# Attention of the next image interleaved with this image's, and shorter gathers in the last tile of deformable sampling

**Trace summary.** One profiled execution on the slowest core, in us unless ns is written; L12 is line 12 of the kernel. 1 busy time (PEld: TensorE's weight loads), 2 busy tenths in 40 slices (PEclk: granted clock), 3 DMA queues, 4 the chain that ended last, 5 costly groups with the idle time before them and its releaser, 6 DMA issues. The chain is left out here.

```text
span 10609.9 us, 190556 instructions
## 1 busy us (share of the span) xinstructions
PE 8157.2 (77%) x50816; PEld 4900.1 (46%) x50816; DVE 7523.5 (71%) x17479; ACT 4101.9 (39%) x9487; POOL 4809.6 (45%) x6769
## 2 busy tenths in 40 slices
PE   8888888888888888885577777777777777766783
PEld 4444444444444444442455555555555555554331
DVE  7776667777666677773677777777777777765664
ACT  4444444544444444542222333232323233222445
POOL 2222222222222222223777777777777777773000
PEclk9999999999999999997788888888888888877986
DMA  0000000000000000004777777777777777773205
GB/s 17 13 14 14 13 13 14 11 4 14 14 14 14 13 14 14 1 8 136 231 235 238 239 241 231 235 238 235 236 235 235 233 243 240 228 219 119 73 0 194
DMA packets 374890, 1254.48 MB, mean 118 GB/s; under 512 B 70424, under 2 KB 71960, under 8 KB 359448
## 3 DMA queue, kind: packets, MB, share of 16 engines
q0 software_dynamic: 285696, 950.77, 30.4%
q1 hardware_dynamic: 85640, 265.63, 6.6%
q10 hardware_dynamic: 2448, 25.69, 0.6%
HBM read 1055.68 MB, written 186.12 MB: 117 GB/s over the span
## 5 line engine op out<-in xcount | busy, mean ns | idle before, releaser
L272 POOL DMA_INDIRECT sa_got<-scratch_table,sa_idx x3600 | 3621.8, 1006 | 1198.8 <-issue 1022.0
L914 POOL COPY at_kvsel<-at_kv 128x128 f32 x3136 | 1162.8, 372 | 3580.9 <-issue 3237.0
L339 DVE SCALAR_TENSOR_TENSOR sa_got<-sa_got,sa_frac 128x256 f32<-128x256 f32 (+1 forms) x3600 | 1528.8, 479 | 956.5 <-DMA sa_got<-scratch_table,sa_idx 868.3
L510 PE MATMUL sa_p_turn<-sa_ident,sa_smp 128*128 128x128 f32 (+1 forms) x3600 | 730.7, 322 | 1117.9 <-DVE sa_smp L344 1109.9
L658 ACT ACTIVATE sa_samp<-sa_p_turn 128x384 f32<-128x384 f32 (+1 forms) x1200 | 580.7, 487 | 2070.1 <-PE sa_p_turn L510 2065.8
L1229 DVE SCALAR_TENSOR_TENSOR at_oimg<-at_vpad,at_taps,at_oimg (+1 forms) x1584 | 1090.8, 689 | 114.2 <-DVE at_oimg L1217 67.6
L510 PEld LDWEIGHTS sa_p_turn<-sa_ident,sa_smp 128*128 128x128 f32 (+1 forms) x3600 | 486.4, 166 | 1341.3 <-issue 1322.6
L344 DVE SCALAR_TENSOR_TENSOR sa_smp<-sa_got,sa_frac 128x128 f32<-128x128 f32 (+1 forms) x3600 | 1054.8, 348 | 42.6
L518 PE MATMUL sa_p_conv<-sa_samp,sa_wdcn 128*128 128x256 f32 x3744 | 981.0, 414 | 9.4 <-ACT sa_img L667 9.4
L1373 ACT ACTIVATE at_probT<-at_bank 128x512 f32<-128x512 f32 x784 | 468.2, 597 | 1073.6 <-PE at_bank L994 1073.6
L1016 PE MATMUL at_bank<-at_vpad,at_diag 128*128 (+1 forms) x2016 | 865.0, 543 | 0.0
(11 more groups left out here) (232 smaller groups left out, 13530.5 us busy)
## 6 DMA issues: line engine op xcount, KB each, us to landing
scratch_table<-sa_trow SPq DMA_DIRECT2D x416, 256.0 KB
sa_got<-scratch_table,sa_idx POOLq DMA_INDIRECT x3600, 3.8
at_flat<-in_x SPq DMA_DIRECT2D x16, 1568.0 KB, 10.1
scratch_after<-at_oimg SPq DMA_DIRECT2D x16, 1568.0 KB, 6.8
sa_shared<-scratch_after SPq DMA_DIRECT2D x16, 1568.0 KB, 9.8
sa_xin<-scratch_after SPq DMA_DIRECT2D x64, 392.0 KB, 6.0
scratch_after<-sa_img ACTq DMA_DIRECT2D x16, 1568.0 KB, 7.5
qu_xin<-scratch_after SPq DMA_DIRECT2D x16, 1568.0 KB, 6.5
```

What stands on the lines that cost most here:

```text
L272: pool.indirect_dma_start(out=got[rows, slot, k, :], out_offset=None, in_=tables[j][:, :], in_offset=bass.IndirectOffsetOnAxis(ap=idx[rows ...
L339: last = dve.scalar_tensor_tensor(out=got[rows, slot, k, 0:2 * C], in0=got[rows, slot, k, 2 * C:4 * C], scalar=frac[rows, j, 3 * g + k, t, ...
L510: last = pe.transpose(p_turn[(j + t + g) % 2][:, k * TP:k * TP + m], smp[0:m, g, k, :], ident[0:m, 0:m])
L914: copy = pool.tensor_copy(kvsel[:, buf(odd, v), :, k, :], kv[:, bass.ds(src, 1), :, :].rearrange("c o t p -> c (o t) p"))
```

**Old kernel.**

- measured time, median of 3 (lowest to highest): 10608.41 us (10594.52 to 10612.95)
- profiled execution: its own time / span of its trace: 10611.57 us / 10609.9 us
- busy share of the span: PE 77%, PEld 46%, DVE 71%, ACT 39%, POOL 45%
- mean granted TensorE clock, of full speed: 0.882
- attention / sampling: the first 18 of 40 slices / about the next 19

**Reference program.**

```python
# layer 0, per image: 7 x 7 windows of 8 x 8 pixels, 4 heads, each window attends to its 4 best windows
x = x + dwconv3x3(x)                       # "position"
y = layer_norm(x); q, k, v = y @ qkv_w + qkv_b
idx = top_k(mean_q_win @ mean_k_win.T, 4)
o = softmax(q @ k[idx]) @ v[idx] + dwconv5x5(v)
x = x + o @ wo + wo_b
x = x + gelu(layer_norm(x) @ w1 + b1) @ w2 + b2
# layer 1: deformable 3x3 convolution; for each of 9 taps a bilinear sample at a computed position
out = sum(w_dcn[tap] @ bilinear(x, position[tap]) for tap in range(9))
x = relu(group_norm(out) + x)
# layers 2 (FFT mixing) and 3 (quantised convolutions) follow
```

**Patch.** In attention, the next image's convolution, residual, mean, variance and norm are issued inside this image's window loop, one row of pixels beside each row of windows. Its q, k and v projections and choice of windows are issued in this image's tail, beside the output projection and second norm; the first 5x5 rows come before the last MLP product. For the PSUM banks this takes, the score tile has one buffer instead of two, and each of k, v and q has one bank. The first image is prepared ahead of the loop. The input is padded on the host, so the copy into the padded tile goes; GpSimd copies the new residual into place. In sampling, the two 64-partition halves of the last tile hold two taps at once, so that it takes five gathers instead of nine.

```diff
# PE, window loop
 def scores(n, i, odd, v):
     pe.wait_ge(S["sel"], at(n + 1))
-    pe.wait_ge(S["exp"], at(n - 1))
+    pe.wait_ge(S["exp"], at(n))
...
+                        if more:
+                            if v == 0:
+                                conv(b + 1, r, range(DVE_TAPS3, 7))
+                            if v == 1:
+                                conv(b + 1, r, range(7, 9))
+                            if v == 3:
+                                mean(b + 1, r)
+                            if v == 6:
+                                var(b + 1, r, odd)
# PE, tail
+            def projections(b, c):
+                pe.wait_ge(S["y"], at(NCK * b + c + 1))
...
+                pe.wait_ge(S["kcopy"], at(NCK * b + c))
+                pe.wait_ge(S["vcopy"], at(NCK * b + c))
+                pe.wait_ge(S["vpad"], at(NCK * b + c))
+                pe.wait_ge(S["qc"], at(NCK * b + c))
+                pe.sem_inc(S["issue_pe"], 1)
+                for t, k in ((1, 4), (2, 5), (0, 6)):
+                    last = pe.matmul(bank[k][:, 0:CPX], wqkv[:, t * C:(t + 1) * C], y[:, NWIN * c:NWIN * (c + 1), :], start=True, stop=True)
+                last.then_inc(S["kv"], 1)
...
                 for c in range(NCK + 2):
                     if c < NCK:
                         out_proj(b, c)
                     if 1 <= c <= NCK:
                         mean2(b, c - 1)
                     if c >= 2:
                         var2(b, c - 2)
+                    if more and c == 0:
+                        choose_means(b + 1)
+                    if more and c == 1:
+                        choose_logits(b + 1)
+                    if more and c < NCK:
+                        projections(b + 1, c)
                 for c in range(NCK + 1):
                     if c < NCK:
-                        mlp_in(b, c)
+                        mlp_in(b, c, more)
+                    if c == NCK and more:
+                        first_lepe(b + 1)
                     if c >= 1:
                         mlp_out(b, c - 1)
+            for c in range(NCK):
+                conv(0, c, range(DVE_TAPS3, 9))
+                mean(0, c)
+                var(0, c, c % 2)
# DVE, window loop
+                        if more:
+                            if v == 0:
+                                position(b + 1, r, 0)
+                                position(b + 1, r, 1)
+                            if v == 1:
+                                position(b + 1, r, 2)
+                                position(b + 1, r, 3)
+                            if v == 2:
+                                residual(b + 1, r)
+                            if v == 3 and not first:
+                                norm(b + 1, r - 1, 1 - odd)
+                            if v == 4:
+                                deviation(b + 1, r, odd)
+                            if v == 5 and not first:
+                                window_sums(b + 1, r - 1)
# DVE, tail
+                for c in range(NCK + 4):
                     if c < NCK:
                         residual2(b, c)
-                    if c >= 1:
+                    if 1 <= c <= NCK:
                         deviation2(b, c - 1)
...
+                    if more and 1 <= c <= NCK:
+                        image_values(b + 1, c - 1)
                     if c >= 4:
                         norm2(b, c - 4)
# ACT, tail (in the window loop: square, log_var and deviate of one row)
+                for c in range(1, NCK + 3):
                     if c <= NCK:
                         square2(b, c - 1)
-                    if c >= 2:
+                    if 2 <= c <= NCK + 1:
                         log_var2(b, c - 2)
                     if c >= 3:
                         deviate2(b, c - 3)
+                    if more and c <= NCK:
+                        copy_kv(b + 1, c - 1)
+                        queries(b + 1, c - 1)
# sampling
+        halved = lambda t: t == TILES - 1
+        taps_of = lambda t, g: PAIRED[g] if halved(t) else range(3 * g, 3 * g + 3)   # PAIRED = ((0, 1), (2, 3), (4,))
+        rows_of = lambda t, tap: HALF if halved(t) and tap == 4 else TP
...
-                            for k in range(3):
+                            for k, tap in enumerate(taps_of(t, g)):
+                                rows = slice(0, rows_of(t, tap))
                                 pool.indirect_dma_start(out=got[rows, slot, k, :], out_offset=None, in_=tables[j][:, :],
-                                                        in_offset=bass.IndirectOffsetOnAxis(ap=idx[rows, j, t, 3 * g + k:3 * g + k + 1], axis=0)).then_inc(s_got[slot], 16)
+                                                        in_offset=bass.IndirectOffsetOnAxis(ap=cells[rows, tap:tap + 1], axis=0)).then_inc(s_got[slot], 16)
```

More of the change, by code:

```diff
@@ L49 @@
 GROUPS = 3
+HALF = TP // 2
+PAIRED = ((0, 1), (2, 3), (4,))
 NG = 6
@@ L187, in ring @@
             n = (j * TILES + t) * GROUPS + g
-            return n % NG, q * (2 * TILES * GROUPS // NG) + n // NG
+            slot = n % NG
+            short = 16 * (3 - len(PAIRED[slot % GROUPS]))
+            halved_at = ((slot // GROUPS + 1) * TILES - 1) * GROUPS + slot % GROUPS
+            return slot, q * (48 * (2 * TILES * GROUPS // NG) - short) + 48 * (n // NG + 1) - (short if n >= halved_at else 0)
         def dest(name, g0, m):
@@ L332, in lerp @@
                 n = group(p, t, g)
-                rows = slice(0, rows_in(t))
-                slot, use = ring(q, j, t, g)
-                dve.wait_ge(s_got[slot], 48 * use + 48)
+                slot, landed = ring(q, j, t, g)
+                parts = (lambda tap: frac_two[0:rows_of(t, tap), j, tap, :]) if halved(t) else (lambda tap: frac[:, j, tap, t, :])
+                dve.wait_ge(s_got[slot], landed)
                 dve.wait_ge(S["turned"], at(n - GROUPS + 1))
                 dve.sem_inc(S["issue"], 1)
-                for k in range(3):
-                    last = dve.scalar_tensor_tensor(out=got[rows, slot, k, 0:2 * C], in0=got[rows, slot, k, 2 * C:4 * C], scalar=frac[rows, j, 3 * g + k, t, 0:1],
+                for k, tap in enumerate(taps_of(t, g)):
+                    rows = slice(0, rows_of(t, tap))
+                    last = dve.scalar_tensor_tensor(out=got[rows, slot, k, 0:2 * C], in0=got[rows, slot, k, 2 * C:4 * C], scalar=parts(tap)[:, 0:1],
                                                     in1=got[rows, slot, k, 0:2 * C], op0=ALU.mult, op1=ALU.add)
@@ L342, in lerp @@
                 dve.wait_ge(S["mixed"], n + 1)
-                for k in range(3):
-                    last = dve.scalar_tensor_tensor(out=smp[rows, g, k, :], in0=got[rows, slot, k, C:2 * C], scalar=frac[rows, j, 3 * g + k, t, 1:2],
+                for k, tap in enumerate(taps_of(t, g)):
+                    rows = slice(0, rows_of(t, tap))
+                    last = dve.scalar_tensor_tensor(out=smp[rows, g, k, :], in0=got[rows, slot, k, C:2 * C], scalar=parts(tap)[:, 1:2],
                                                     in1=got[rows, slot, k, 0:C], op0=ALU.mult, op1=ALU.add)
@@ L508, in turn_group @@
                 pe.sem_inc(S["issue"], 1)
-                for k in range(3):
+                for k, tap in enumerate(taps_of(t, g)):
+                    m = rows_of(t, tap)
                     last = pe.transpose(p_turn[(j + t + g) % 2][:, k * TP:k * TP + m], smp[0:m, g, k, :], ident[0:m, 0:m])
@@ L756, in pixel_bases @@
     import numpy as np
-    n = np.minimum(np.arange(TILES * TP), HW - 1).reshape(TILES, TP).T
+    n = np.arange(TILES * TP)
+    n = np.where(n < HW, n, n - HALF).reshape(TILES, TP).T
     return np.stack([n // W + 1, n % W + 1], 2).astype(np.float32)
@@ L850, in share, with chunk @@
             return total * v // NWIN
-        def std1(c):
-            return kv[:].rearrange("c w t p -> c (w t p)")[:, 2 * CPX * c:2 * CPX * c + CPX]
         def std2(c):
             return x1[:, ck(c)]
[L858 to L862, removed]
+        def chunk(a, c):
+            return a[:, bass.ds(c * CPX, CPX)]
         def ck(c):
@@ L874, in load, with choice, store @@
             def load(b):
-                sp.dma_start(flat[:], x_d[bass.ds(b, 1)].rearrange("o c n -> (o c) n")).then_inc(S["load"], 16)
-            load(0)
+                sp.dma_start(padded[:].rearrange("c h w -> c (h w)"), x_d[bass.ds(b, 1)].rearrange("o c n -> (o c) n")).then_inc(S["load"], 16)
+            def choice(b):
+                sp.wait_ge(S["topidx"], at(b + 1))
+                sp.wait_ge(S["sel"], at(NW * b))
+                sp.dma_start(chosen[:].rearrange("o (w k) -> o w k", k=TOPK), top_at[:, 0:TOPK]).then_inc(S["chosen"], 16)
+            def store(b):
+                sp.wait_ge(S["fin"], at(NCK * (b + 1)))
+                sp.dma_start(out_img[bass.ds(b, 1)].rearrange("o c n -> (o c) n"), z[:]).then_inc(S["stored"], 16)
             def serve(b, more):
                 if more:
[L881 to L891, removed]
```

(199 more changed lines are left out.)

256 lines of the change are left out of this document (122 added, 134 removed).

**Estimate beforehand.** VectorE was taken to bound the windows and GpSimd sampling. Net +11 us for each of 15 images (+165), +40 for the first image and -84 in sampling gave +121: 10730 us, 8 times in 10 between 10570 and 10880.

**Outcome.** New time over old: 1.0379, so slower.

The changed kernel takes 11006.93 us (median of 4; 11001.96 to 11015.56) against 10607.56 us: 1.0379 times the time before, 95% interval 1.0361 to 1.0397. That is +399 us, where +121 was forecast; 11007 lies above the range.

The account below looks back on a forecast made before the run.

Parts of the forecast that it names:

- The sum: Whole kernel: +165 us for 15 images, +40 ahead of the first, -84 in sampling, together +121 us.
- Windows: Attention's window loop: VectorE sets the pace, so some 60 added vector instructions of about 0.65 us cost +39 us an image.
- the single buffer: Window loop: one score buffer in place of two adds perhaps 1 us an image.
- Joint tail: Output projection and second norm with next image's projections: operations in series, about 8 us a chunk, 56 for seven chunks.
- Outside the windows: Rest of an image, preparation, tail and MLP: 128 us become 99, a saving of 29 an image.
- The 128 us that the sum began with: Time of an image outside its windows before the change, from an image of 297 us with windows of 168.9.
- The strongest way to the other side: Tail of attention: copies run ahead, 4.6 us a chunk, 32 in place of 56; 360 us gained, near 10370; faster: 0.20.
- First image: Ahead of the image loop: preparation, now chunk after chunk, is some 40 us longer, an estimate.
- Sampling: Sampling stage: GpSimd sets the pace at 1.34 us a gather; 64 fewer save up to 86 us, 84 counted.

**Why the prediction was right about the direction and a third of the size.**

The main cause: the interleaving put 37 us of VectorE records an image into the window loop, where VectorE already set the pace, and the windows grew from 168.9 to 210.3 us; the rest of an image, from which the work came, shrank only from 131 to 114, because the joint tail (output projection and second norm, with the next image's projections) became one serial chain of 10 us a chunk, a seventh of an image. That is about 25 us lost on each of 15 images, 74 more ahead of the loop and 13 in the last image; sampling gave 67 back. Result: 11006.93 against 10607.56 us. The sum fell short by 278 us, and most of that is the joint tail.

- **Windows, forecast +40 us an image because VectorE has no room: right, 41.4.** Records of VectorE account for 36.8, forecast 39. With the same VectorE work and two score buffers in place of one, the windows still took 207.7 us in place of 210.6 (both without TensorE's added products there), so the single buffer is worth about 3, where 1 was forecast. Leaving out three of TensorE's five added convolution products in each row moved the time by 1 us. But VectorE is not the only limit: one buffer alone costs the kernel before 218 us, and with 14.5 us of VectorE's added taps left out only 4.3 an image came back; most of the rest turned into waits for exponentials. So the chain from scores to exponentials, with one buffer, lies just under VectorE's work. ScalarE, which makes the exponentials, also got 12 us an image of added work; what that is worth was not measured.
- **Joint tail, forecast serial at 8 us a chunk and 56 in all: right in kind, short in size; this step failed most.** It measured 10.1 us a chunk and 71.7 in all. The sum was two products, the deviation, six ScalarE operations and three projections at 0.77 us each, at full clock. The term that it had wrong is the projections: after 3.9 us of waiting TensorE ran at a granted 0.50, and they took 4.0 us in place of 2.3. With the waits filled by products that nobody reads, in four of the seven chunks, such a chunk took 8.5 us and the kernel 115 us less, 7.7 an image; over all seven chunks the clock would be some 11 of the 15.7 us (estimate, 1.6 a chunk). Outside the windows 17 us were saved in place of 29: 12 an image, about 180 us of the 278. The 128 us that the sum began with were also 3 too few, since an image takes 300.4 us from one's first scores to the next one's, not 297.
- **The strongest way to the other side, a tail that streams at 4.6 us a chunk, did not come, but the order alone kept it away.** With keys, values and queries copied ahead of the square and the padded values written ahead of the deviation, a chunk took 5.0 us, the tail 44.1, and the kernel 10582.6 us: 24 below the kernel before, while sampling alone is worth 67. So even then attention is about 44 us slower than in the kernel before. An image then takes 297 us in place of 300, so the saved preparation just pays for the windows, and what is left over is ahead of the first scores, 72 us, and in the last image's windows. The forecast for this case was a gain of 360 us, to 10370; the order gave 424, from a time that lay higher.
- **First image, forecast +40 us: 74.** Up to the first scores, before and after:

```profile
core 0: us, PE busy (x) PEld busy (x) DVE busy (x) ACT busy (x) POOL busy (x), PEclk, DMA share, GB/s
0.00:91.90 91.90, 65.55 (x164) 31.40 (x164) 53.36 (x111) 28.72 (x46) 8.46 (x16) 0.98 0.13 44
```

```profile
core 0: us, PE busy (x) PEld busy (x) DVE busy (x) ACT busy (x) POOL busy (x), PEclk, DMA share, GB/s
0.00:166.00 166.00, 95.67 (x164) 39.53 (x164) 54.27 (x111) 26.16 (x44) 9.62 (x22) 0.75 0.08 26
```

TensorE's same 164 records took 30 us longer at a mean granted clock of 0.75 in place of 0.98, which the forecast left out. The rest of the 74 was not taken apart by a run.

- **Last image, no term in the sum: +13 us.** It has no next image and no added work, but it has the single score buffer: its windows took 182.2 us in place of 169.6.
- **Sampling, forecast 84 to 86 us from 64 gathers at 1.34: measured 67 (54 to 89 by the interval).** In the trace the gathers from first to last take 78 us less, 1.22 for each one left out, which lies within the interval. That GpSimd sets the pace was read from the trace and not tested by itself.

Terms taken from one image come back 15 times, and so do their errors: the range of about 155 us on either side was an error of 10 us an image, and the clock alone took 8.

**What to carry to other kernels.**

Before work moves beside other work, look who has room in the stage it goes to: free time on TensorE is no use if VectorE's share of the same work lands on a VectorE that sets the pace; here 37 us of VectorE's work lengthened the windows by 41. When two chains are joined in one loop, follow each engine's program order for one turn: an instruction that is ready but stands behind one that waits makes two chains into one, and moving three copies and one addition ahead was worth 424 us here. And a wait on TensorE costs more than its length if the products behind it start at the low clock: 4.0 us in place of 2.3 here. A buffer given up for the new stage is also given up where nothing was moved in: 13 us in the last image.

**What the runs showed of the hardware that was not expected.**

Extra products on TensorE made the kernel faster: 300 of them, five in the wait of each of four chunks of 15 images, took 115 us off, since the projections behind them ran at a granted 1.00 in place of 0.50.
